# A windowed-attention block: two heads joined in the softmax steps, and other orders on four engines

## What was changed

- The three score banks are ordered 1, 4, 5, so that heads 1 and 2 lie in neighbouring banks. Maximum, difference, exponential and sum run once for head 0 and once for heads 1 and 2 together. The semaphores count two for a unit instead of three.
- VectorE: the last sum and the inverse come ahead of the second statistics.
- GpSimd, in each attention step: the multiplies by the inverse come ahead of both lower halves. Before, they stood between the two.
- ScalarE: the upper half of the first group moves from ahead of the second exponential to behind the two copies of oT.
- SyncE, in the MLP phase: a turned unit is sent ahead of the second part of a store. In the first batch, 4 units are loaded up front, not 6, the later loads are spread otherwise, and a unit is fetched ahead of the next being sent.
- Start: GpSimd waits for one constant only, the clearing of rows is spread between the first statistics, and ScalarE waits for less.

The core of the diff (the other places follow from the counts of two, and from the moved turn_h1):

```diff
@@ -146,7 +146,7 @@
 
         psum = ctx.enter_context(nc.psum_tensor("psum", [P, 8, 512], FP32))
 
-        S_BANKS = (1, 5, 4)
+        S_BANKS = (1, 4, 5)
         PT_BANKS = (2, 7, 3)
         QK_BANKS = (0, 2, 7, 0)
         PV_BANKS = (3, 6)
...
@@ -323,10 +324,10 @@
                     send_turned(batch + i + 4, turned_late, n)
                     store(batch_row + i // 2, i % 2, slice(0, 3))
                     fetch_late(batch + i + 4, n)
+                    if i >= 2:
+                        send_h1(batch + BATCH + i + 1, turned1_late)
                     if i % 2:
                         store(batch_row + i // 2, 1, slice(3, 6))
-                    if i >= 2:
-                        send_h1(batch + BATCH + i + 1, turned1_late)
                 for i in range(BATCH - 4, BATCH):
                     if i < BATCH - 1:
                         send_h1(batch + BATCH + i + 1, turned1_late)
...
@@ -336,18 +337,17 @@
                         fetch_h1(batch + BATCH + AHEAD, 1)
                     store(batch_row + i // 2, i % 2)
 
-            for n in range(6):
+            loaded = 4
+            for n in range(loaded):
                 load_unit(n)
             for s in range(-5, BATCH):
-                if -1 <= s + 3 and 0 <= s + 4 <= BATCH + 2:
-                    send_h1(s + 4, turned1_early)
                 if s >= -3:
                     fetch_h1(s + 3, (s + 3) % 2)
-                if s < 0:
-                    load_unit(2 * s + 16)
-                    load_unit(2 * s + 17)
-                else:
-                    load_unit(s + 16)
+                if 0 <= s + 4 <= BATCH + 2:
+                    send_h1(s + 4, turned1_early)
+                for n in range(loaded, min(loaded + (2 if -2 <= s < 5 else 1), SLOTS)):
+                    load_unit(n)
+                    loaded = n + 1
                 if s in (7, 9, 13):
                     n = (7, 9, 13).index(s)
                     send_turned(n, turned_early, n)
...
@@ -516,11 +516,10 @@
                         lower_early(0, s - 12, s - 12, copy_h2T_early(s - 12, s - 12))
                     if s == 14:
                         finish2(next(calls), 4, 4, 2)
-                    if s >= -3:
-                        copy_hT_lower(s + 3, (s + 3) % 2, 0)
                     if s >= -1:
                         normalise_probs(s + 1, (s + 1) % 2)
                     if s >= -3:
+                        copy_hT_lower(s + 3, (s + 3) % 2, 0)
                         copy_hT_lower(s + 3, (s + 3) % 2, 1)
                 return next(calls)
 
...
@@ -550,8 +549,8 @@
                         finish2(call + 5, batch + 6, 6, 2)
                     if s == 13:
                         lower_early(b, batch + 1, 1, copy_h2T_early(batch + 1, 1))
+                    normalise_probs(batch + s + 1, (s + 1) % 2)
                     copy_hT_lower(batch + s + 3, (s + 3) % 2, 0)
-                    normalise_probs(batch + s + 1, (s + 1) % 2)
                     copy_hT_lower(batch + s + 3, (s + 3) % 2, 1)
                 return call + 6
 
...
@@ -618,7 +617,7 @@
                 pe.wait_ge(h1_back[parity], 8 * (u - parity) + 16)
                 for g in range(2):
                     if g == 0:
-                        need(shift_done, HEADS * (u - 1) + 2)
+                        need(shift_done, 2 * u)
                     else:
                         need(oT_copied, 2 * (u - 1))
                     for t in range(TILES // 2):
...
@@ -813,9 +812,9 @@
                 nc.scalar.activation(v[:, buffer, 2 * g:2 * g + 2, :, :].rearrange("p q w c -> p (q w c)"),
                                      psum[:, V_BANKS[g], 0:GROUP], ACT.Copy).then_inc(v_copied, 1)
 
-            def exps(u, buffer, h):
-                act.wait_ge(shift_done, HEADS * u + h + 1)
-                block_p = probs[:, buffer, h, :, :]
+            def exps(u, buffer, first, heads):
+                act.wait_ge(shift_done, 2 * u + min(first, 1) + 1)
+                block_p = probs[:, buffer, first:first + heads, :, :]
                 nc.scalar.activation(block_p, block_p, ACT.Exp, scale=SCALE).then_inc(exp_done, 1)
 
             def copy_oT(u, parity):
...
@@ -835,18 +834,16 @@
                     for h in range(HEADS):
                         copy_probsT(back, h)
                 if not absent(middle):
-                    exps(middle, 1 - half, 0)
+                    exps(middle, 1 - half, 0, 1)
                 if not absent(front):
                     copy_qk(front, 0)
                     copy_qk(front, 1)
-                copy_hT_upper(u + 3, 1 - half, 0)
                 if not absent(middle):
-                    exps(middle, 1 - half, 1)
+                    exps(middle, 1 - half, 1, 2)
                 if not absent(back):
                     copy_oT(back, 0)
                     copy_oT(back, 1)
-                if not absent(middle):
-                    exps(middle, 1 - half, 2)
+                copy_hT_upper(u + 3, 1 - half, 0)
                 if not absent(front):
                     copy_qk(front, 2)
                     copy_qk(front, 3)
...
@@ -886,9 +883,8 @@
             act.dma_start(b2_all[:, :], b2.partition_broadcast(P)).then_inc(weights_in, 16)
             act.dma_start(wo_w[0:C, :], wo.rearrange("h d c -> (h d) c")).then_inc(weights_in, 16)
             act.sem_inc(gelu_done, GELU_AHEAD)
-            act.wait_ge(rows_cleared, 6)
+            act.wait_ge(rows_cleared, 3)
             act.dma_start(wo_w[ONES:ONES + 1, :], bo.rearrange("(a n) -> a n", a=1)).then_inc(weights_in, 16)
-            act.wait_ge(consts_set, 5)
 
             nc.scalar.preload_act_table_set("natural_log_exp_and_others")
 
...
@@ -940,12 +936,13 @@
         @block.vector
         def _(dve):
 
-            nc.vector.memset(minus_half[:, :], -0.5).then_inc(consts_set, 1)
-            for rows in (qkv_w[C:P, :, :], wo_w[C:P, :], w1_w[C:P, :], h_raw[0][C:P, :], h_raw[1][C:P, :], oT[C:P, :]):
+            nc.vector.memset(minus_half[:, :], -0.5).then_inc(half_set, 1)
+
+            def clear(rows):
                 nc.vector.memset(rows, 0.0).then_inc(rows_cleared, 1)
-            dve.wait_ge(rows_cleared, 6)
-            for t in (*h_raw, oT):
-                nc.vector.memset(t[ONES:ONES + 1, :], 1.0).then_inc(consts_set, 1)
+
+            for rows in (qkv_w[C:P, :, :], wo_w[C:P, :], w1_w[C:P, :]):
+                clear(rows)
 
             def slot_of(u):
                 return u % SLOTS if isinstance(u, int) else u & (SLOTS - 1)
...
@@ -1001,38 +1014,32 @@
             for whole, (upper, lower) in split:
                 nc.vector.tensor_tensor(lower, whole, upper, ALU.subtract).then_inc(weights_ready, 1)
 
-            def turn_h1(u, turned):
-                if not (isinstance(u, int) and u == 0):
-                    wait_apart(dve, h1_left, 16 * u)
-                dve.wait_ge(ln1_ready, u + 1)
-                nc.vector.transpose(
-                    turned.rearrange("p (b w t r) -> p t b w r", b=CBLOCKS, t=TILES, r=4),
-                    normed1[:, :, :].rearrange("p t (b w r) -> p t b w r", b=CBLOCKS, r=4)).then_inc(h1_turned, 1)
-
-            def maxima(u, h):
-                if h == 0:
+            def scored(first, heads):
+                return psum[:, S_BANKS[first]:S_BANKS[first] + heads, :].rearrange("p h (t k) -> p h t k", k=WT)
+
+            def maxima(u, first, heads):
+                if first == 0:
                     dve.wait_ge(scores_done, u + 1)
-                nc.vector.tensor_reduce(
-                    row_max[:, h, :], psum[:, S_BANKS[h], :].rearrange("p (t k) -> p t k", k=WT),
-                    AXIS.X, ALU.max).then_inc(max_step, 1)
-
-            def shift(u, buffer, h):
-
-                dve.wait_ge(max_step, HEADS * u + h + 1)
+                nc.vector.tensor_reduce(row_max[:, first:first + heads, :], scored(first, heads),
+                                        AXIS.X, ALU.max).then_inc(max_step, 1)
+
+            def shift(u, buffer, first, heads):
+
+                dve.wait_ge(max_step, 2 * u + min(first, 1) + 1)
                 nc.vector.tensor_tensor(
-                    probs[:, buffer, h, :, :], psum[:, S_BANKS[h], :].rearrange("p (t k) -> p t k", k=WT),
-                    row_max[:, h, :].unsqueeze(2).to_broadcast((P, TILES, WT)),
+                    probs[:, buffer, first:first + heads, :, :], scored(first, heads),
+                    row_max[:, first:first + heads, :].unsqueeze(3).to_broadcast((P, heads, TILES, WT)),
                     ALU.subtract).then_inc(shift_done, 1)
 
-            def sums(u, buffer, h):
-
-                dve.wait_ge(exp_done, HEADS * u + h + 1)
-                nc.vector.tensor_reduce(prob_sum[:, h, :], probs[:, buffer, h, :, :],
+            def sums(u, buffer, first, heads):
+
+                dve.wait_ge(exp_done, 2 * u + min(first, 1) + 1)
+                nc.vector.tensor_reduce(prob_sum[:, first:first + heads, :], probs[:, buffer, first:first + heads, :, :],
```

(57 more changed lines are left out.)

## What the kernel has to compute

```python
h = _ln(win, ln1_g, ln1_b)
q = einsum('ntc,chd->nthd', h, wq) + bq      # k and v alike
scores = einsum('nqhd,nkhd->nhqk', q, k) * (1.0 / np.sqrt(KD))
attn = jax.nn.softmax(scores, axis=-1)
o = einsum('nhqk,nkhd->nqhd', attn, v)
win = win + einsum('nqhd,hdc->nqc', o, wo) + bo
h2 = _ln(win, ln2_g, ln2_b)
win = win + jax.nn.gelu(h2 @ w1 + b1, approximate=False) @ w2 + b2
```

## The kernel as it stood

| | |
|---|---|
| median of three | 4981.71 us (4978.55 to 4986.31) |
| profiled execution | 4989.5 us, its span 4987.7 us |
| TensorE busy | 4775.3 us, 96% |
| VectorE busy | 4086.5 us, 82% |
| ScalarE busy | 3930.3 us, 79% |
| GpSimd busy | 3912.2 us, 78% |
| TensorE in the first and second fortieth of the span | 5 and 8 tenths |
| chain that ended last | PE 25%, POOL 18%, issue 15%, DVE 14%, ACT 10%, DMA 8%, SPq 6% |

### Profiler output for the unedited kernel

How to read it: one execution, slowest core, us unless ns; L and a number is a source line. 1 busy time by engine, 2 the same in 40 slices (tenths; PEclk the granted TensorE clock), 3 DMA queues, 4 the chain that set the end, 5 groups by cost and what they waited for, 6 DMA issues and landing times.

```text
span 4987.7 us, 289241 instructions
## 1 busy us (share of the span) xinstructions
PE 4775.3 (96%) x109308; PEld 3917.1 (79%) x109308; DVE 4086.5 (82%) x8754; ACT 3930.3 (79%) x8309; POOL 3912.2 (78%) x4457
## 2 busy tenths in 40 slices
PE   5899999999999999999999999999999999999999
PEld 4687787878878788787877878778787877878877
DVE  6787878878788887878878788787887878888787
ACT  5787878778787777878778787787877878777787
POOL 5786868868688786878868788686886868878687
PEclk9899999999999999999999999999999999999999
DMA  4343343433434344353433434334343343534334
GB/s 125 96 143 115 111 154 102 152 106 121 142 100 161 101 128 128 102 166 101 134 119 105 162 99 145 112 111 154 102 152 100 125 138 98 166 100 127 125 106 163
DMA packets 374740, 622.61 MB, mean 125 GB/s; under 512 B 38761, under 2 KB 241226, under 8 KB 374282
## 3 DMA queue, kind: packets, MB, share of 16 engines
q1 hardware_dynamic: 372720, 618.28, 39.8%
q10 hardware_dynamic: 1562, 0.50, 0.0%
HBM read 310.35 MB, written 308.28 MB: 124 GB/s over the span
## 4 chain that ended last, share of the span: by engine, by line
PE 25%; POOL 18%; issue 15%; DVE 14%; ACT 10%; DMA 8%; SPq 6%; DVEq 3%; ACTq 0%; POOLq 0%
PE psum L734 10%; PE psum L720 10%; POOL probs L391 7%; POOL hT_lower L398 5%; DVE normed L1067 4%; DMA h_raw_odd<-turned_rows 4%; SPq L276 4%; DVE stats L961 3%; ACT normed L779 3%; POOL rstd L430 3%; DVE normed L1060 3%; DMA turned_rows<-probs 2%; DMA h_raw_even<-turned_rows 2%; ACT probs L819 2%; ACT hT_upper L790 2%
## 5 line engine op out<-in xcount | busy, mean ns | idle before, releaser
L779 ACT ACTIVATE normed<-stream,shift,rstd 128x96 f32 (+1 forms) x2176 | 811.0, 461 | 277.5 <-DVE probs L1008 266.2
L391 POOL TENSOR_TENSOR probs<-probs,prob_inv 128x512 f32<-128x512 f32 x771 | 783.0, 1043 | 294.1 <-DVE prob_inv L1038 293.8
L430 POOL TENSOR_TENSOR rstd<-variance,minus_half 128x16 f32<-128x16 f32 (+1 forms) x265 | 795.7, 3003 | 20.7
L808 ACT ACTIVATE gelu_odd<-psum 128x512 f32<-128x512 f32 x768 | 419.0, 599 | 480.0 <-PE psum L658 477.4
L961 DVE BATCH_NORM_STATS2 stats<-stream 128x6 f32 (+2 forms) x4224 | 719.0, 244 | 19.4 <-issue 11.4
L1030 DVE TENSOR_REDUCE prob_sum<-probs 128x8 f32<-128x512 f32 x771 | 522.8, 678 | 191.6 <-ACT probs L819 190.1
L398 POOL TENSOR_TENSOR hT_lower<-h_raw_odd,hT_upper 96x512 fp32r<-96x512 f32 x258 | 331.7, 1286 | 404.4 <-ACT hT_upper L790 392.7
L734 PEld LDWEIGHTS psum<-w_w,gelu_odd 128*64 128x64 f32 x12288 | 511.3, 137 | 59.6 <-issue 59.6
L1022 DVE TENSOR_TENSOR probs<-psum,row_max 128x512 f32<-128x512 f32 x771 | 533.3, 692 | 26.6
L1015 DVE TENSOR_REDUCE row_max<-psum 128x8 f32<-128x512 f32 x771 | 526.9, 683 | 30.7 <-PE psum L645 20.1
L734 PEld LDWEIGHTS psum<-w_w,gelu_even 128*64 128x64 f32 x12288 | 511.2, 137 | 48.3 <-issue 48.3
(11 more groups left out here) (100 smaller groups left out, 11490.4 us busy)
## 6 DMA issues: line engine op xcount, KB each, us to landing
turned_rows<-probs SPq DMA_DIRECT2D x416, 384.0 KB, 2.4
h_raw_odd<-turned_rows SPq DMA_DIRECT2D x242, 384.0 KB, 3.9
stream<-in_x SPq DMA_DIRECT2D x272, 192.0 KB, 3.5
h_raw_even<-turned_rows SPq DMA_DIRECT2D x130, 384.0 KB, 3.6
out<-stream SPq DMA_DIRECT2D x256, 192.0 KB
stream<-in_x SPq DMA_DIRECT2D x272, 180.0 KB
out<-stream SPq DMA_DIRECT2D x256, 180.0 KB
oT<-turned_rows SPq DMA_DIRECT2D x112, 384.0 KB, 3.5
```

Of the source, the lines that this page charges most:

```text
L391: nc.gpsimd.tensor_tensor(block_h, block_h, inv, ALU.mult).then_inc(probs_ready, 1)
L430: nc.gpsimd.tensor_tensor(flat(rstd), variance[:, 0:n], minus_half[:, 0:n], ALU.pow)\
L779: last = nc.scalar.activation(normed1[:, t, :], stream[:, slot, t * C:(t + 1) * C], ACT.Identity, bias=shift1[:, index, t:t + 1], scale=rs ...
```

## On the chip

Run time went down by 2.5%.

The changed kernel took 4854.82 us (median of four, 4854.23 to 4870.55) against 4981.78 us before: ratio 0.9752, interval 0.9731 to 0.9773, so 127 us faster. The profiled execution took 4854.36 us, its span is 4852.6 us. The span before is 4987.7 us, from an execution 8 us above the median, so the spans differ by 135 us.

The account below looks back on a forecast made before the run. The prediction took TensorE, busy 96% of the attention phase, to set the pace. It summed 4981.7 - 26 (attention) - 6 (start) to about 4950 us, range 4905 to 4988.

Parts of the forecast that it names:

- the 26 us: Attention phase: net gain forecast from the new order, 40 of 54 us of TensorE's idle time won, some 14 us lost.
- The faster direction: Whole kernel: faster was given a chance of 0.77, within 0.2% 0.13, slower 0.10.
- The inverse moved ahead of the statistics comes about 1.2 us earlier: Attention steps where GpSimd also finishes a statistic: inverse before statistics, multiply before lower half; the multiply ends about 1.2 us earlier.
- this loss: Attention phase: VectorE's statistics and extra work delay the attention add, on which TensorE's transposes also wait; some 14 us lost.
- The joined operations' saved starts are mostly hidden: VectorE and ScalarE: joining operations saves instruction starts, but these are mostly hidden; no gain was counted in the sum.
- 54 us of idle time for the taking: TensorE, steady attention part: 31.8 us waiting for GpSimd's multiply before transposes, 22.4 us for its lower half before Q/K projections.
- The lower half comes last and is late for the projection: Eleven loaded attention steps per batch: 0.4 us late, with a late add cancelling the inverse's gain; 70 us more, 5052 us.
- Nothing of the MLP phase was in the sum: MLP phases: the forecast sum held only 26 us from attention and 6 us from the start, no MLP term.
- The start and the first batch give 6 us: First fortieth of the span, TensorE half busy: earlier first statistics and four loads instead of six give 6 us.

## Looking back

### Why the prediction was wrong

The direction was right, the size wasn't: 32 us were forecast as the gain, 127 us measured. In the traces, whose spans differ by 135 us, the shortfall has three parts. The later attention phases won 65 us and not 26, the MLP phases 38 and not 0, the start and the first batch 32 and not 6. The step that failed first is the one behind the 26 us: that the earlier inverse and the earlier multiply win by themselves. The faster direction rested on it, and those two orders alone made the kernel before 107 us slower.

**The main cause.** In a step of the attention phase VectorE needs ScalarE's last exponential for its sum and inverse. The change puts the exponentials of the second and third head, joined, ahead of ScalarE's two copies of oT, and the upper half behind those copies. Without these places the two orders that the prediction counted on lose time. With the upper half alone put back ahead of the joined exponential the changed kernel took 4928.2 us, 73 more, and VectorE's waits for exponentials in one attention phase rose from 10.0 to 18.8 us. With only the earlier inverse and the earlier multiply added to the kernel before, heads apart, the upper half early and the last exponential behind the copies, it took 5091.4 us, 107 more than before, with 23.6 us of such waits. The late upper half added to that, still ahead of the last exponential, gave 5044.3 us, with 22.4 us of such waits. What remains up to the fast kernel is joining, the last exponential's place, and the other parts. VectorE's waits point at the last exponential's place (22.4 us where it stands behind the copies, 11.6 us where it stands ahead of them, heads apart in both), but the place was not changed alone, so its share of the time is argued and not shown. The other two causes are shown by runs of their own: the order of send and store in the MLP phase (35 us), and the ring in the first batch, described below.

Point by point:

- *The inverse moved ahead of the statistics comes about 1.2 us earlier, part of 1.37 us given back to the wait for the exponentials; with the multiply ahead of the lower half this wins 26 us net.* This step failed. With these two orders alone changed in the kernel before, the inverse came no earlier (9.3 us after the step's first scores, both times) and the statistics were pushed behind it, so the attention add was late: TensorE's weight loads waited 11.2 us for it in one phase instead of 4.2. The prediction named this loss and put it at 14 us; here each later attention phase got 6.7 us longer, some 100 us in 15. In the full change the inverse came 1.5 us earlier, 0.5 us of it by VectorE's order and the rest by the other parts. There the statistics put back cost 32 us and the multiply put back behind the first lower half 27 us.
- *The joined operations' saved starts are mostly hidden.* Wrong. With the two heads again one instruction each, in the same places, the changed kernel took 35 us more. VectorE was 82% busy over the span, but in the attention steps its pass through the heads set when the attention add came: TensorE's weight loads waited 5.0 us for the add in one phase, against 3.3 us joined. A difference over 1024 columns took 1.22 us, two over 512 took 0.69 us each. The Trainium skill, "VectorE: DVE Perf Modes", in the section "The TRN2 errata — SBUF-src ops pay a fixed extra latency per instruction", gives (N + 151) / 0.96 ns for a float32 tensor_tensor add of N columns. An estimate by it is 1.22 us for 1024 columns and 0.69 us for 512. The trace agrees, for a difference that reads one operand from PSUM.
- *The waits of TensorE in the steady part are 54 us of idle time for the taking, of 93 us in all.* Undersized. The 15 later attention phases won 65 us, where the matmuls' idle rows ahead of transposes and projections show 32 us less. The same waits read longer in the rows of the weight loads: 154.3 us of idle ahead of the transposes' weight loads in the whole program before, 55.2 us after. The matmul row, 68.3 us, was taken as the whole price. One part of the mechanism was right: the wait for the multiply went, from 66.9 us in the weight loads' row to 0.5. But the wait for the attention add, 62.8 us before, was not expected to shrink, and it fell to 49.6.
- *The lower half comes last and is late for the projection.* This loss, named as the way to a slower kernel, came in small: the idle time ahead of the projections rose by 15 us in the whole program (24.7 to 39.7 us), where 70 us were feared.
- *Nothing of the MLP phase was in the sum,* though the change names its new order of send and store. It won 38 us. With the second part of a store alone put back ahead of the send, the kernel took 35 us more. A turn on VectorE had waited 1.61 us and the like for that send, with the lower half for TensorE's up-projection behind it in order.
- *The start and the first batch give 6 us.* They gave 32: the first scores came 9.2 us earlier, and the first batch's attention phase took 210.7 us instead of 233.5. It had been a ring through a transfer (4.06 us), in which ScalarE stood at the early upper half and SyncE fetched only behind the next send. Both put back made the phase 242.7 us, the send order alone 211.2, the upper half alone 203.9. TensorE's granted clock was 0.83 to 0.88 between 120 and 200 us before, and 1.00 after the change. What that cost is open: the chain of waits of the kernel before holds no work of TensorE between 90 and 240 us. The Trainium skill, "TensorE: Matmul & The Clock Gate", "What's actually happening", says that the default state is throttled and activity releases it. The traces agree in this: between 80 and 280 us before, the clock fell to 1.2 GHz behind each wait of 1.9 to 3 us for ScalarE's copy of oT and rose again while TensorE worked, and after the change, with such waits at 1.1 us or less in the same stretch, it stayed at 2.4 GHz.

The parts don't add: put back one by one they cost 73, 35, 35, 32, 27 and 13 us, 215 in all, for a change of 127 us (the 13 are not clear of the spread of the runs). And the kernel with the early upper half and the early send together was back at the time of before (ratio 0.9989), while it still had the joining, the inverse, the multiply and the MLP order, which cost 35, 32, 27 and 35 us when they were put back alone.

### What to carry to other kernels

Before moving an operation ahead of filler work, look at what it waits for. If its input comes from another engine's program order, the filler stood in a wait and was nearly free, and moving it behind can cost more than it brings until that other engine's order is changed too. Judge such reorderings together, and test them together. Look also at whether an engine that stands at a transfer holds up the work that leads to the next transfer: here either of two moves opened such a ring, and the second added nothing to the first.

Read the cost of TensorE's waits from the weight loads' rows beside the matmuls', and price each phase for itself, the one that the change names last too.

### What the runs showed of the hardware

- For the same 3072 transposes the matmuls' busy time was 440.9 us before and 391.3 us after, with 154.3 and 55.2 us of idle time ahead of the weight loads: transposes cut in two by a wait overlap less (1.29 and 0.66 us in two pieces, 1.53 us in one), so a part of each wait stands in the trace as busy time of matmuls. Of the 50 us of busy time, 0.9 are of the first batch, where the clock was lower.
- Between 120 and 160 us the kernel before had TensorE busy for 32.38 of 40 us and a mean granted clock of 0.83, the changed one for 32.75 us and 1.00. The single waits for the copy of oT were up to 2.9 us before, up to 1.1 us after. The kernel before with two orders changed and the upper half late lies between: in its first batch the waits ahead of the transposes were up to 1.8 us, the clock fell behind some of them and not behind others, and its mean was 0.91 to 0.96 between 80 and 240 us. A low clock also stretches the matmuls themselves (the output projections' median was 364 ns between 80 and 240 us before, 246 ns after), so equal busy time is not equal work: the trace has 888 of TensorE's instructions in the 40 us before and 972 after.
